# The value product of the first loop turned round: fp32 probabilities on four column strips, scaled by turned inverse sums, and an opening in order of need

### What is the reference?

```python
def _L0_gnn_ref(x, adj, Wq, Wk, Wv, Wo):
    ...
    q, k, v = heads(x @ Wq), heads(x @ Wk), heads(x @ Wv)
    scores = jnp.einsum('bhnd,bhmd->bhnm', q, k) / sqrt_dk
    scores = jnp.where(adj.astype(bool)[:, None], scores, -jnp.inf)
    attn = jax.nn.softmax(scores, axis=-1)
    out = jnp.einsum('bhnm,bhmd->bhnd', attn, v)
    out = out.transpose(0, 2, 1, 3).reshape(b, n, d)
    return jax.nn.relu(out) @ Wo
...
x = x + _L0_gnn_ref(_layernorm(x, axis=-1), adj, L0_gnn_Wq, L0_gnn_Wk, L0_gnn_Wv, L0_gnn_Wo)
x = x + _L0_ffn_ref(_layernorm(x, axis=-1), ...)          # gates in the first loop, routing behind it
x = x + _L1_gnn_ref(adj, _layernorm(x, axis=-1), ...)
x = x + _L1_ffn_ref(_layernorm(x, axis=-1), ...)
```

### What was edited?

The value product is turned round: v, now kept in fp32, is the weight (128 x 32, one head to each strip of 32 columns of the array) and the turned probabilities, kept in fp32, are what streams, 256 columns in one matmul. A frame has 16 such matmuls (32 recorded instructions) in place of 96 in fp16. The product comes out turned already, so the inverse sums are turned to meet it: DVE writes them 32 wide to 128 x 512, PE turns them into a half of a PSUM tile, ACT copies them to SBUF, and DVE scales with them straight into oT. Copies of the turned probabilities: six halves by ACT, two by DVE, into four SBUF tiles. The orders of the streams follow. In the opening, loads come in the order x of graph 0, wq, wk, x of graph 1, and so on; each engine sets a share of the starting counts of semaphores, which GpSimd set alone; and the splitting of wv, the gate weights and the first-layer weights moves behind that of wq and wk, the last into the first frames.

```diff
-        v_hi = pair("v_hi", [P, NT, D], F16)
-        v_lo = pair("v_lo", [P, NT, D], F16)
-        probsT_hi = pair("probsT_hi", [P, 4, NT, P], F16)
-        probsT_lo = pair("probsT_lo", [P, 4, NT, P], F16)
-        o_sb = pair("o_sb", [P, NT, D])
+        v1 = pair("v1", [P, NT, D])
+        probsT1 = [sb(f"probsT1_{u}", [P, 4, NT, P]) for u in range(4)]
+        rinv_wide = sb("rinv_wide", [P, NT, D])
+        rinvT = sb("rinvT", [P, KD, N])
...
+        turned_sums = big[0][:, 1, :].rearrange("p (c n) -> p c n", n=N)
...
-            for g in range(2):
-                load(0, g)
-            for dst, src in ((wq_sb, wq), (wk_sb, wk), (wv_sb, wv), (wo_sb, wo)):
+            sp.dma_start(x_in[0][:, :, :], tiles(x[0])).then_inc(x_loaded[0].sem, 16)
+            for dst, src in ((wq_sb, wq), (wk_sb, wk)):
                 sp.dma_start(dst[:, :, :], src.rearrange("(c p) n -> p c n", p=P)).then_inc(weights_in, 16)
-            sp.dma_start(gw_sb[:, :, :], gate_w[0].rearrange("(c p) n -> p c n", p=P)).then_inc(weights_in, 16)
+            sp.dma_start(x_in[1][:, :, :], tiles(x[1])).then_inc(x_loaded[1].sem, 16)
+            sp.dma_start(adj_in[0][:, :, :], tiles(adj[0])).then_inc(adj_loaded[0].sem, 16)
+            sp.dma_start(wv_sb[:, :, :], wv.rearrange("(c p) n -> p c n", p=P)).then_inc(late_weights_in, 16)
+            sp.dma_start(gw_sb[:, :, :], gate_w[0].rearrange("(c p) n -> p c n", p=P)).then_inc(late_weights_in, 16)
+            sp.dma_start(adj_in[1][:, :, :], tiles(adj[1])).then_inc(adj_loaded[1].sem, 16)
+            sp.dma_start(wo_sb[:, :, :], wo.rearrange("(c p) n -> p c n", p=P)).then_inc(late_weights_in, 16)
...
-            for e in events:
-                pool.sem_inc(e.sem, e.n)
...
+            for e in later_events[3::4]:
+                pool.sem_inc(e.sem, e.n)
...
-            def keep_probs(i, g, u):
-                for h in range(2):
-                    n = 8 * g + 2 * u + h + 1
-                    act.wait_ge(turn_made.sem, turn_made.now(i, n))
-                    nc.scalar.activation(probsT_hi[u % 2][:, 2 * h:2 * h + 2, :, :], turned(h),
-                                         ACT.Copy, scale=PROB_SPLIT).then_inc(turn_kept_a.sem, 1)
+            for e in later_events[1::4] + later_events[2::4]:
+                act.sem_inc(e.sem, e.n)
+
+            def keep_probs(i, g, u, halves):
...
+                for h in range(halves):
+                    act.wait_ge(turn_made.sem, turn_made.now(i, 8 * g + 2 * u + h + 1))
+                    nc.scalar.copy(probsT1[u][:, 2 * h:2 * h + 2, :, :], turned(h)).then_inc(turn_kept_a.sem, 1)
...
-                if has(0):
-                    unit_exps(0)
                 if has(1):
                     act.wait_ge(z_turned.sem, z_turned.now(j, h + 1))
                     nc.scalar.activation(zT_hi[h][:, :, :], z_turn(0), ACT.Copy, scale=SPLIT).then_inc(zT_ready.sem, 1)
                 if has(-1):
-                    keep_probs(p, q, 3)
-                    if not has(0):
-                        keep_xl(0)
-                elif has(-2):
-                    keep_xl(1)
-                if has(0):
+                    keep_probs(p, q, 3, 1)
+                if has(0):
+                    if has(-1):
+                        act.wait_ge(turn_made.sem, turn_made.now(p, 8 * q + 6))
+                    unit_exps(0)
+                    if has(-1):
+                        act.wait_ge(turn_made.sem, turn_made.now(p, 8 * q + 8))
...
+                if has(-1):
+                    act.wait_ge(rinv_turned.sem, rinv_turned.now(p, q + 1))
+                    if has(-2):
+                        act.wait_ge(oT_ready.sem, oT_ready.now(i - 1, g + 1))
+                    nc.scalar.copy(rinvT[:, :, :], turned_sums).then_inc(rinvT_kept.sem, 1)
...
-                if has(-1):
-                    act.wait_ge(o_turned.sem, o_turned.now(p, q + 1))
-                    nc.scalar.copy(oT[q][:, :, :], work2(q)).then_inc(oT_ready.sem, 1)
-                if has(0):
-                    keep_probs(i, g, 2)
+                    keep_probs(i, g, 2, 1)
...
-                def values(i, g, u):
-                    for k in range(HC):
-                        if k % 2 == 0:
-                            pe.wait_ge(turn_kept_v.sem, turn_kept_v.now(i, 8 * g + 2 * u + k // 2 + 1))
-                        t, at = k % 2, (2 * u + k // 2) * DK
-                        n = 0
-                        for pT, v_ in ((probsT_hi, v_hi), (probsT_hi, v_lo), (probsT_lo, v_hi)):
-                            for m in range(NT):
-                                ins = nc.tensor.matmul(work2(g)[:, t, at:at + DK], pT[u % 2][:, k, m, :],
-                                                       v_[g][:, m, at:at + DK], start=(n == 0), stop=(n == 5))
-                                n += 1
-                    if u == 3:
-                        ins.then_inc(o_made.sem, 1)
+                def kept(i, g, a, v_):
+                    pe.wait_ge(turn_kept_a.sem, turn_kept_a.now(i, 6 * g + a))
+                    if v_:
+                        pe.wait_ge(turn_kept_v.sem, turn_kept_v.now(i, 2 * g + v_))
+
+                def values(c):
+                    for m in range(NT):
+                        for k in range(HC):
+                            u, s = 2 * c + k // 2, k % 2
+                            ins = nc.tensor.matmul(
+                                work2(q)[k * DK:k * DK + DK, c, :].rearrange("p (t n) -> p t n", t=NT),
+                                v1[q][:, m, (HC * c + k) * DK:(HC * c + k) * DK + DK],
+                                probsT1[u][:, 2 * s:2 * s + 2, m, :], start=(m == 0), stop=(m == NT - 1))
+                    return ins
+
+                def turn_sums():
+                    pe.wait_ge(rinv1_ready.sem, rinv1_ready.now(p, q + 1))
+                    for c in range(KD):
+                        for t in range(NT):
+                            ins = nc.tensor.transpose(turned_sums[:, c, t * P:t * P + P],
+                                                      rinv_wide[:, t, c * P:c * P + P], ident[:, :])
+                    ins.then_inc(rinv_turned.sem, 1)
 
                 if has(0):
                     scores(0)
                 if has(-1):
-                    turn_probs(p, q, 2)
+                    turn_probs(p, q, 2, lambda s: kept(p, q, 3 + s, 0))
+                if has(0):
+                    scores(1)
                 if has(-2):
                     pe.wait_ge(oT_ready.sem, oT_ready.now(i - 1, g + 1))
                     for t in range(NT):
                         ins = product(work2(g)[:, t, :], lambda c: oT[g][:, c, t * P:t * P + P],
                                       lambda c: wo_sb[:, c, :], KD)
                     ins.then_inc(y_made.sem, 1)
-                if has(-1):
-                    values(p, q, 1)
-
-                if has(0):
-                    scores(1)
                 if has(1):
                     pe.wait_ge(z_ready.sem, z_ready.now(j, h + 1))
                     if has(0):
                         pe.wait_ge(max_ready.sem, max_ready.now(i, 4 * g + 1))
                     transposes(z_turn(0), z[h]).then_inc(z_turned.sem, 1)
                 if has(-1):
-                    turn_probs(p, q, 3)
-                    values(p, q, 2)
+                    turn_probs(p, q, 3, lambda s: kept(p, q, 5 if s == 0 else 4, s))
+                    pe.wait_ge(v_kept.sem, v_kept.now(p, q + 1))
+                    if has(-3):
+                        far, _ = near(i, g, -3)
+                        pe.wait_ge(gates_kept.sem, gates_kept.now(far, q + 1))
+                    values(0)
                 if has(0):
                     scores(2)
                 if has(1):
                     if not has(0):
-                        pe.wait_ge(weights_in, 5 * 16)
-                        pe.wait_ge(setup_step, 8)
+                        pe.wait_ge(setup_step, 4)
                     pe.wait_ge(zT_lo_ready.sem, zT_lo_ready.now(j, h + 1))
                     for w, at in (((wq_hi, wq_lo), 0), ((wk_hi, wk_lo), KD)):
                         for m in range(KD):
@@ -1007,30 +1029,37 @@
                                                 lambda b, c: (zT_hi, zT_lo)[b][h][:, c, :])
                     ins.then_inc(qk_made.sem, 1)
                 if has(0):
-                    turn_probs(i, g, 0, first=not has(-1))
-                if has(-1):
-                    values(p, q, 3)
+                    turn_probs(i, g, 0, lambda s: has(-1) and kept(p, q, 6 if s == 0 else 4, 2 * s))
+                if has(-2):
+                    pe.wait_ge(z2_ready.sem, z2_ready.now(i - 1, g + 1))
+                    transposes(work2(g), z[g]).then_inc(z2_turned.sem, 1)
+                if has(-1):
+                    kept(p, q, 6, 2)
+                    values(1).then_inc(o_made.sem, 1)
...
+                if has(-1) and has(0):
+                    turn_sums()
...
-                if has(-1):
```

(139 more changed lines are left out.)

56 lines of the change are left out of this document (29 added, 27 removed).

### What did one profiled run look like?

One profiled execution on the slowest core, in us unless ns is written; L12 is line 12 of the kernel. 1 busy time (PEld: TensorE's weight loads), 2 busy tenths in 40 slices (PEclk: granted clock), 3 DMA queues, 4 the chain that ended last, 5 costly groups with the idle time before them and its releaser, 6 DMA issues.

```text
span 1611.5 us, 38683 instructions
## 1 busy us (share of the span) xinstructions
PE 1488.4 (92%) x12390; PEld 1075.7 (67%) x12390; DVE 1290.6 (80%) x4209; ACT 1126.5 (70%) x3247; POOL 462.2 (29%) x318
## 2 busy tenths in 40 slices
PE   4999999999999999899748999999999999999997
PEld 2778888888888887444336666666666666666663
DVE  5899999999989997585126888888888888888886
ACT  2877777878877887243267777777777777777761
POOL 1111121111111120010343543543443453354320
PEclk9999999999999998899979999999999999999999
DMA  3112112221221212668452222222222222222100
GB/s 112 47 66 72 65 65 69 77 75 65 65 65 65 72 54 67 217 206 225 136 163 75 77 74 79 78 72 79 84 67 85 85 72 78 79 78 72 60 21 20
DMA packets 108307, 136.27 MB, mean 85 GB/s; under 512 B 16938, under 2 KB 78410, under 8 KB 107996
## 3 DMA queue, kind: packets, MB, share of 16 engines
q1 hardware_dynamic: 86172, 109.46, 21.3%
q10 hardware_dynamic: 21440, 24.52, 5.0%
q0 software_dynamic: 640, 1.60, 0.3%
HBM read 91.84 MB, written 43.71 MB: 84 GB/s over the span
## 4 chain that ended last, share of the span: by engine, by line
PE 54%; DVE 27%; issue 9%; ACT 5%; DMA 3%; POOL 1%; DVEq 1%; ACTq 0%; POOLq 0%; SPq 0%
PE big L1099 15%; PE work L891 9%; PE big L891 7%; DVE masked L1319 5%; PE big L943 4%; DVE probsT_lo L1253 4%; DVE x L1607 3%; PE big L902 3%; PE big L885 3%; DVE z L1248 2%; DVE stats L1238 2%; PE turn L956 2%; ACT probsT_hi L676 2%; PE work L968 2%; PE turn L1115 2%
## 5 line engine op out<-in xcount | busy, mean ns | idle before, releaser
L711 ACT ACTIVATE probs<-masked,negmax 128x256 f32<-128x256 f32 x512 | 253.9, 510 | 31.1 <-DVE negmax L1319 31.1
L1581 DVE SCALAR_TENSOR_TENSOR acc<-big,coef_low,acc 128x256 f32<-128x256 f32 x448 | 216.6, 484 | 47.9 <-PE big L1099 33.4
L552 POOL TENSOR_TENSOR rstd<-var,minus_half 128x2 f32<-128x2 f32 x96 | 68.0, 708 | 623.3 <-DVE var L1244 623.2
L1319 DVE CUSTOM_DVE_ANT_0 masked<-big,mask_nm 128x256 f32<-128x256 f32 x512 | 186.3, 420 | 31.2 <-issue 11.6
L658 POOL TENSOR_TENSOR wide_masked<-wide,mask_ds 128x1024 f32<-128x1024 f32 x64 | 184.6, 2910 | 19.7 <-issue 9.6
L1253 DVE SCALAR_TENSOR_TENSOR probsT_lo<-turn,probsT_hi 128x512 f16<-128x512 f32 x256 | 164.6, 684 | 15.3 <-ACT probsT_hi L676 14.8
L676 ACT ACTIVATE probsT_hi<-turn 128x512 f16<-128x512 f32 x256 | 139.8, 601 | 21.9 <-PE turn L956 21.8
L1099 PE MATMUL big<-ew_hi,z_hi 128*128 128x512 f16 x512 | 152.9, 380 | 0.4 <-DVE acc L1581 0.3
L1099 PE MATMUL big<-ew_lo,z_hi 128*128 128x512 f16 x512 | 152.7, 380 | 0.0
L1099 PE MATMUL big<-ew_hi,z_lo 128*128 128x512 f16 x512 | 152.7, 380 | 0.0
L943 PE MATMUL big<-kT,qT 32*128 32x256 f32 x1024 | 146.3, 406 | 2.8 <-DVE v_lo L1253 2.3
(11 more groups left out here) (265 smaller groups left out, 3508.7 us busy)
## 6 DMA issues: line engine op xcount, KB each, us to landing
xl_dram<-xl ACTq DMA_DIRECT2D x27, 520.0 KB, 5.2
xl<-xl_dram SPq DMA_DIRECT2D x27, 520.0 KB, 3.6
wide<-asrc_dram SPq DMA_DIRECT2D x27, 512.0 KB, 4.0
x_in<-in_x_dram SPq DMA_DIRECT2D x32, 256.0 KB, 2.7
adj_in<-in_adj_dram SPq DMA_DIRECT2D x32, 256.0 KB, 2.9
x_keep<-in_x_dram SPq DMA_DIRECT2D x32, 256.0 KB, 2.8
x_dram<-x SPq DMA_DIRECT2D x32, 256.0 KB, 2.1
zt_dram<-z2T SPq DMA_DIRECT2D x32, 256.0 KB, 2.0
```

Source lines behind the costliest of these rows:

```text
L711: ins = nc.scalar.activation(probs[u % 2][:, k, :], masked[u % 2][:, k, :], ACT.Exp, bias=negmax[g][:, u, k:k + 1], scale=-1.0, accum_out= ...
L1319: ins = nc.vector.tensor_tensor_reduce(masked[u % 2][:, k, :], big4(0 if u == 0 else 1)[:, k, :], mask_nm[g][:, k % 2, :], -1.0, -2 * MASK ...
L1581: ins = nc.vector.scalar_tensor_tensor(out=acc[cg][:, t, :], in0=bank[t][:, b * D:b * D + D], scalar=coef_low[cg][:, t, 2 * two + b:2 * tw ...
```

### How fast was the old version?

| | before |
|---|---|
| time, median of 3 runs | 1616.2 us (1616.06 to 1617.09) |
| profiled execution: its time, its span | 1613.21 us, 1611.5 us |
| PE busy (share of the span) | 1488.4 us (92%) |
| DVE, ACT busy | 1290.6 us (80%), 1126.5 us (70%) |
| first loop, one frame (15 frames in 200 to 480 us) | 18.7 us |
| granted TensorE clock, mean | 0.979 |

### Did it help?

New time over old: 0.9709, so faster.

The changed kernel took 1568.6 us (median of 4 runs, 1568.05 to 1570.96) beside 1616.64 us for the kernel before on the same chip: ratio 0.9709, 95% interval 0.9691 to 0.9727, 48 us less. Its profiled execution took 1568.79 us with a span of 1567.0 us.

The account below looks back on a forecast made before the run. The prediction took PE's stream to bound the first loop: 1.1 us a frame x 32 = 35 us, plus 5 us from the opening, made 40 us; with a little kept by dependencies it forecast 1579 us, range 1557 to 1600.

Parts of the forecast that it names:

- the sum: Whole kernel: 35 us saved over 32 frames of the first loop plus 5 us net before them, 40 us in all.
- The sum for a frame: First loop: PE's stream 0.9 us shorter and 0.2 us less PE idle time, together 1.1 us a frame.
- PE sets the pace: First loop: PE, busy 269.8 of 280 us, bounds the frame, so the change pays through PE's stream and its waits.
- DVE falls by 4 us a frame: First loop: DVE's load drops from 17.1 to about 13 us a frame, which may remove part of PE's idle time.
- The nine passes: DVE in each frame of the first loop: passes of 0.69 us each, which the change was to remove.
- wider reciprocal: DVE in each frame: an added cost, counted with two copies inside the net saving of some 4 us.
- The strips: Value product on PE: matmuls on 32-column strips work side by side, 2.0 us a frame, perhaps 1.8, against 2.8 before.
- The opening: Before the first frames: first scores start 7 us sooner with weight splitting moved and first z earlier; net gain 5 us.
- the moved passes: Weight splitting moved out of the way of the first scores; it takes back some of 7 us, leaving 5 net.
- The other side: First loop: reordered streams wait on each other, 1.5 us of new waits a frame, giving 1624 us; slower had chance 0.05.

### Why was the prediction right, and where its reasons were wrong?

The forecast was 1579 us, range 1557 to 1600, faster; measured were 1568.6 us, 48 us less where the sum had 40 and the forecast 37. The sum for a frame, 0.9 us of TensorE's (PE's) stream and 0.2 us of its idle time, is close to the measured 0.79 and 0.37, together 1.16 us (19.20 to 18.04 us). But what it stood on, a pace set by TensorE and a VectorE (DVE) relieved by 4 us a frame, was wrong in both parts, and that the total came near is partly luck, as shown below. A frame is the time from one graph's residual sum to the next in the steady part of the first loop.

**The main cause.** A frame of the kernel before was 18.50 us of TensorE's work and 0.70 us in which TensorE stood idle, nearly all of it in three waits for VectorE: for the normalised input of the next graph, for the normalised residual sum of an earlier one, and for the low part of that sum's turned form. VectorE works through its stream in order and had 17.55 us of work in the 19.20 us, so these three came late. The change shortened TensorE's work to 17.71 us and ended all three waits; only 0.33 us of waiting for the wide inverse is left, which makes 18.04 us. Neither half pays alone. With TensorE's work cut by 0.8 us a frame and nothing else, the three waits grew from 9.4 to 17.9 us in 280 us, and the frame fell by only 0.31 us. With eight VectorE passes a frame left out, and TensorE's work and every order as they were, the waits fell to 1.4 us in 280 us, the frame to 18.35 us and the kernel to 0.9782 of its time. With the same passes kept but reading other data, so that no other engine waited for them, the frame was 19.37 us and the ratio 1.0038. So it is the time of the passes in VectorE's stream that counts, not their place between ScalarE's copy and TensorE's next product.

The change took only a net 1.02 us of work from VectorE (17.55 to 16.53 us a frame), and that alone does not explain why the three waits ended. With TensorE cut and VectorE relieved of 0.57 us in the old order, the waits were still 18.0 us in 280 us. The new order has its part: the normalised input of the next graph is now ready 3.9 us before TensorE takes it, where TensorE used to wait for it. How much of the frame is the order and how much the lighter VectorE was not separated.

**"PE sets the pace" is the step that failed.** It was read from busy shares of 96% for TensorE and 91% for VectorE. A cut of TensorE alone by 0.8 us a frame, with one of the three value terms left out, moved the frame by 0.31 us (19.20 to 18.90) and the kernel by 0.5% (0.9948), where 0.9 us a frame at full price would have been 29 us. TensorE's work was 96% of the frame and VectorE's 91%, and each waited for the other. The chain of waits of the kernel before said so: in 200 to 480 us VectorE's row maxima had 11.4% of it and its low parts of the probabilities 10.2%, beside 11.1% for TensorE's scores:

```profile
by line: issue 14.3%; DVE masked L1319 11.4%; PE big L943 11.1%; DVE probsT_lo L1253 10.2%; PE big L902 6.9%; PE work L891 5.3%; PE turn L956 5.2%; ACT probsT_hi L676 5.2%; PE work L968 4.8%; DVE stats L1238 3.6%; PE big L885 3.3%; DVE z L1
```

**"DVE falls by 4 us a frame" failed mainly through one term.** The nine passes left and two copies came, as foreseen, but the "wider reciprocal" was given at most 0.8 us (9 x 0.69 less two copies of 0.69 is 4.8 us, less the 4 forecast) and measured 3.35 us in place of 0.25. So VectorE fell from 17.55 to 16.53 us and not to 13. Smaller parts are that a pass takes 0.64 us of the stream and not 0.69, as successive passes overlap, and that normalising the input takes 0.3 us a frame more. The kernel before had the price of the reciprocal in its own groups:

```profile
L1364 DVE RECIPROCAL rinv<-rowsum 128x16 f32<-128x16 f32 x32 | 7.8, 245 | 0.0
...
L1444 DVE RECIPROCAL rowi<-row 128x64 f32<-128x64 f32 x8 | 4.4, 553 | 0.3
```

From 16 to 64 elements it takes 308 ns more, 6.4 ns an element; for 512 elements that gives 553 + 448 x 6.4 = 3.4 us. With 16 inverses made first (246 ns) and copied 32 wide (428 ns), the changed kernel took 1548.7 us, ratio 0.9584: the frame fell to 17.66 us, with TensorE busy for all of 280 us, and the first residual sum came 3.35 us sooner. VectorE then had 14.0 us of work a frame, near the 13 that the prediction counted on, and the time lies below the forecast range of 1557 to 1600 us. So the reciprocal, whose cost was missed, made up for gains that were missed too; that the forecast held is in this part luck. The Trainium skill, page "VectorE: DVE Perf Modes", section "First, the fixed hardware budget", says that Reciprocal is an iterative divide with a repeat count of 8. No run here looks inside the instruction; what the traces show is its time, 3348 ns beside 428 ns of a copy for 512 elements.

**The strips** were right: 2.00 us a frame measured for the value product, 1.8 to 2.0 forecast, 2.76 before. With all 128 columns as weights and nothing side by side, a unit took 3.55 us in place of 1.00, and the kernel 1706.7 us. The Trainium skill, "TensorEngine Tiling (Array Packing)", section "Theoretical Speedup", gives up to 4x for a dimension of 32 or less; here it was 3.55 times.

**The opening** was forecast at 5 us net, 7 us for the first scores less what the moved passes take back, and measured at 6: with the old opening put back into the changed kernel, the ratio was 0.9746 for 0.9709, and the last residual sum came 6.0 us later. The first scores start 10.5 us sooner than before; 8.6 us of that are the opening's, and the moved passes took 2.6 us back.

**Not forecast** were 3 us in the first frames and 6.6 us in the last three, where the streams fill and run dry (51.07 us before, 44.45 us after). Leaving out the eight VectorE passes alone shortened the last three to 47.5 us, cutting TensorE's work alone to 48.9 us; the two together come to 5.7 of the 6.6 us, though they were not tried together.

**The other side**, new waits of 1.5 us a frame from the reordered streams, did not come: the one steady wait of TensorE is 0.3 to 0.4 us, for the wide inverse, and with the short inverse it is gone.

Open: what the new order is worth by itself. The changed order was never run with the old passes. One run shows that place matters: with TensorE cut and VectorE's pass for the low part of v left out too, the frame stayed at 18.90 us, as VectorE then waited 0.7 us for the gate product, the next thing in its stream that TensorE feeds. The changed kernel has the same TensorE work and 0.45 us less of VectorE's, and its frame is 0.86 us shorter; if VectorE's work is worth at most its own length, some 0.4 us are the order's, an estimate from these two runs.

### What carries over to other kernels?

Where two engines are both above 90%, price a change by each engine's stream for one period, work plus idle time, and not by the busiest one: here a cut of TensorE alone by 0.8 us returned 0.3. Ask which products the busiest engine waits for and what stands ahead of them in the other stream; the list of its waits names them. Price each new instruction from rows of the same operation at two sizes, as a wider one may not be cheap; a short inverse and a broadcast copy saved 2.7 us of VectorE's stream a frame against a wide inverse, of which 0.39 reached the frame. And look at the next thing in the stream behind work that is to be taken out: here 0.6 us of a VectorE pass became a wait of 0.7 us for TensorE and was worth nothing.

### What was not expected of the hardware?

VectorE's reciprocal takes about 6.3 ns an element: (3348 - 245) / 496, from 512 and 16 elements a partition. A copy in SBUF that wrote the same 128x512 took 428 ns. Fp32 matmuls on four strips of 32 columns, with all 128 rows in use, ran 3.55 times as fast as the same number over the whole width (1.00 and 3.55 us for 16 recorded instructions, both at a granted clock of 1.00).
